# ScalarE's rounding of the phase sequences in three steps, and SELU's exponential one point behind its rectifiers

### What does this kernel compute?

```python
y = jnp.einsum('bthk,btkhd->bthd', w, xg).reshape(Bq, Tq, Cq)   # w: softmax over 31 taps
y = y.transpose(0, 2, 1) + bias[None, :, None]
z = jax.lax.conv_general_dilated(y, Wc, (1,), 'VALID', dimension_numbers=('NCH', 'OIH', 'NCH'))
z = z + bc[None, :, None]
z = jax.nn.selu(z.transpose(0, 2, 1))
return z @ W2.T + b2
...
h = _L0_tok_ref(x, ...)
h = h + _L0_attn_ref(_layernorm(h, axis=-1), ...)
h = h + _L0_ffn_ref(_layernorm(h, axis=-1), ...)
h = h + _L1_attn_ref(_layernorm(h, axis=-1), ...)
h = h + _L1_ffn_ref(_layernorm(h, axis=-1), ...)
```

### Which lines change?

The four roundings of a pair were done together at the end of step 17. They are now done two in step 17, one in step 18 and one in step 19, each with its own signal, and the two parts of the split on VectorE move from steps 18 and 19 to 19 and 20, each with a wait for the parts that it reads. SELU's exponential is an event of its own, one point behind the rectifiers; VectorE's add moves one point later too, and with it `W2_STEP`, from step 20 to 21. In the setup, where `setup_events` takes the events by chunk, the exponential still follows the rectifiers directly.

```diff
--- before.py
+++ after.py
@@ -179,8 +179,8 @@
 
 
 
-ACT_EVENTS = {"e": (0, 1), "selu": (4, 2)}
-DVE_EVENTS = {"U": (1, 1), "U1": (2, 1), "z02": (3, 1), "z13": (4, 1), "add": (4, 3)}
+ACT_EVENTS = {"e": (0, 1), "selu": (4, 2), "exp": (4, 3)}
+DVE_EVENTS = {"U": (1, 1), "U1": (2, 1), "z02": (3, 1), "z13": (4, 1), "add": (4, 4)}
 
 
 def conv_points(parity, at):
@@ -205,11 +205,12 @@
 PHASES_OF_NEXT = 30
 BANDS_AT = {first + n + LAG: (tb, n) for tb, first in MIX_FROM.items() for n in range(2 * TILES)}
 FIRST_OF = [next(n for n, w in enumerate(WORK) if w[0] * NPROD + w[1] == c) for c in range(CHUNKS)] + [len(WORK)]
-LAST_EVENT = max([p.group_at[(OC - 1, 4)] + 3 - HEAD - POINTS - STEP0 for p in (STEADY, SECOND)] + [TAIL_STEP])
+LAST_EVENT = max([p.group_at[(OC - 1, 4)] + 4 - HEAD - POINTS - STEP0 for p in (STEADY, SECOND)] + [TAIL_STEP])
 W2_STEP = LAST_EVENT + 1
 
 PHASES_AT = [2, 5, 11]
-SPLIT_AT = [TAIL_STEP + 1, TAIL_STEP + 2]
+ROUND_AT = {TAIL_STEP: (0, 1), TAIL_STEP + 1: (2,), TAIL_STEP + 2: (3,)}
+SPLIT_AT = [TAIL_STEP + 2, TAIL_STEP + 3]
 assert SPLIT_AT[-1] < STEPS - HEAD and W2_STEP < STEPS - HEAD
 
 
@@ -623,7 +624,7 @@
         selu_ready = Signal("selu_ready", OC)
         h0_ready = Signal("h0_ready", 2)
         seq_ready = Signal("y_phases_ready")
-        seq_hi_ready = Signal("y_phases_hi_ready")
+        seq_hi_ready = Signal("y_phases_hi_ready", 4)
         y_split = Signal("y_split")
         step_conv = Signal("dve_step_conv", None)
         step_seq = Signal("dve_step_phases", None)
@@ -1448,13 +1449,14 @@
                     act.activation(y32[:, parity(tb), t * TT:(t + 1) * TT], L[:, 0:TT], ACT.Identity,
                                    bias=tok_bias[:, 0:1]).then_inc(y_ready.h, 1)
 
-            def seq_round(k):
-                act.wait_ge(seq_ready.h, seq_ready.at(k, 1))
-                if not (isinstance(k, int) and k == 0):
-                    act.wait_ge(conv_done.h, conv_done.at(back(k, 1), CHUNKS))
-                for n, src in seq_of:
-                    ins = act.activation(seq_hi[:, n], src, ACT.Copy)
-                ins.then_inc(seq_hi_ready.h, 1)
+            def seq_round(k, parts):
+                if parts[0] == 0:
+                    act.wait_ge(seq_ready.h, seq_ready.at(k, 1))
+                    if not (isinstance(k, int) and k == 0):
+                        act.wait_ge(conv_done.h, conv_done.at(back(k, 1), CHUNKS))
+                for i in parts:
+                    n, src = seq_of[i]
+                    act.activation(seq_hi[:, n], src, ACT.Copy).then_inc(seq_hi_ready.h, 1)
 
             def load_filters(k, i):
 
@@ -1487,6 +1489,9 @@
                     bank = Cb[C_AT[("group", o, 0)][0]]
                     act.activation(ce, bank[:, 0:2 * PM].rearrange("p (h b m) -> p h b m", h=2, b=2), ACT.Copy)\
                         .then_inc(e_copied.h, 1)
+                elif name == "exp":
+                    act.activation(zn, zn, ACT.Exp, scale=-1.0)\
+                        .then_inc(zexp_ready.h, 1)
                 else:
                     act.wait_ge(cv_taken.h, cv_taken.at(k, 4 * o + 4))
                     if o >= 1 or not (isinstance(k, int) and k == 0):
@@ -1495,8 +1500,6 @@
                         .then_inc(zn_ready.h, 1)
                     act.wait_ge(zn_ready.h, zn_ready.at(k, o + 1))
                     act.activation(z, z, ACT.Relu, bias=conv_ba[:, o:o + 1], scale=1 / (CS * ALPHA))
-                    act.activation(zn, zn, ACT.Exp, scale=-1.0)\
-                        .then_inc(zexp_ready.h, 1)
 
             def conv_at(ro, at):
                 for ahead, p in conv_points(ro.parity, at):
@@ -1566,8 +1569,8 @@
                     if ro.tl is not None and s == 2:
                         tok_exp(ro.tl)
                     conv_at(ro, STEP0 + s)
-                    if ro.parity == 1 and ro.next_pair is not None and s == TAIL_STEP:
-                        seq_round(ro.next_pair)
+                    if ro.parity == 1 and ro.next_pair is not None and s in ROUND_AT:
+                        seq_round(ro.next_pair, ROUND_AT[s])
 
             def round_filter(i):
                 wait_filter(act, i)
@@ -1620,7 +1623,7 @@
                     store_filter(n // 2)
             round_filter(5)
             store_filter(3)
-            seq_round(0)
+            seq_round(0, range(4))
             for dst, src in layer_loads:
                 act.dma_start(ap(dst) if not isinstance(dst, bass.AP) else dst, src).then_inc(s_curw, 16)
             for i in range(LAG, CHUNKS + LAG + 2):
@@ -1646,7 +1649,7 @@
                     conv_event(0, name, o)
 
             copy_offsets(PAIRS)
-            seq_round(1)
+            seq_round(1, range(4))
             every_batch(act, iteration)
             for n in range(LATE_PARTS):
                 late(B - 1, n)
@@ -1739,8 +1742,7 @@
 
             def phases_split(k, part):
 
-                if part == 0:
-                    dve.wait_ge(seq_hi_ready.h, seq_hi_ready.at(k, 1))
+                dve.wait_ge(seq_hi_ready.h, seq_hi_ready.at(k, 3 + part))
                 for n, src in seq_of[0:3] if part == 0 else seq_of[3:]:
                     ins = dve.tensor_tensor(seq_lo[:, n], src, seq_hi[:, n], ALU.subtract)
                 if part == 1:
```

### Where does the old version spend its time?

One profiled execution on the slowest core, in us unless ns is written; L12 is line 12 of the kernel. 1 busy time (PEld: TensorE's weight loads), 2 busy tenths in 40 slices (PEclk: granted clock), 3 DMA queues, 4 the chain that ended last, 5 costly groups with the idle time before them and its releaser, 6 DMA issues.

```text
span 2206.4 us, 47550 instructions
## 1 busy us (share of the span) xinstructions
PE 1848.2 (84%) x17168; PEld 1486.0 (67%) x17168; DVE 1492.1 (68%) x4963; ACT 890.0 (40%) x2197; POOL 754.8 (34%) x630
## 2 busy tenths in 40 slices
PE   3678999999999999999999999999989877076660
PEld 2576777887788778878887878788866555044440
DVE  4785465778777877787777777777777777254440
ACT  2453544545454545453545454434435441021110
POOL 1000000005051414232332323232514336768885
PEclk9998999999999999999999999999999898587775
DMA  6773844535253434433342424143300000076765
GB/s 210 264 266 114 278 159 161 179 102 157 76 155 120 125 95 122 133 105 109 107 130 79 123 81 143 52 132 92 99 5 7 8 20 12 8 139 117 115 89 74
DMA packets 167560, 251.51 MB, mean 114 GB/s; under 512 B 67361, under 2 KB 122980, under 8 KB 166576
## 3 DMA queue, kind: packets, MB, share of 16 engines
q10 hardware_dynamic: 43656, 153.58, 21.5%
q0 software_dynamic: 56672, 51.14, 10.9%
q1 hardware_dynamic: 67016, 43.91, 7.6%
HBM read 203.03 MB, written 87.40 MB: 132 GB/s over the span
## 4 chain that ended last, share of the span: by engine, by line
PE 61%; DVE 11%; DMA 10%; issue 8%; ACT 5%; POOL 3%; ACTq 1%; SPq 0%; POOLq 0%; DVEq 0%
PE W L1028 28%; PE Cb L1028 22%; PE L L1028 5%; PE W L1201 5%; DMA odd_sum_dram<-qv 5%; DMA out<-qv 3%; POOL slots_dram L944 2%; PE L L1056 1%; DVE area_h L2073 1%; POOL odd_sum_dram L1008 1%; DMA ring<-filters_dram 1%; ACT conv_s L1494 1%; ACT area_h L1519 1%; DVE ring L2123 1%; ACT area_b L1445 1%
## 5 line engine op out<-in xcount | busy, mean ns | idle before, releaser
L1028 PE MATMUL Cb<-seq_hi,ring 128*128 128x174 f16 x4356 | 571.7, 240 | 20.1 <-DVE seq_lo L1745 10.4
L944 POOL DMA_INDIRECT slots_dram<-rows,slot_i x384 | 466.2, 1214 | 121.4 <-issue 121.4
L1028 PE MATMUL Cb<-seq_lo,ring 128*128 128x174 f16 x2178 | 505.9, 239 | 0.0
L1028 PEld LDWEIGHTS Cb<-seq_hi,ring 128*128 128x128 f16 x4356 | 385.8, 97 | 51.1 <-DVE seq_lo L1745 11.1
L932 POOL TENSOR_TENSOR rstd<-ve,minus_half 115x3 f32<-115x3 f32 x64 | 60.9, 952 | 992.2 <-DVE ve L1811 526.3
L1561 ACT ACTIVATE area_k<-W 115x345 f32<-115x345 f32 x384 | 175.6, 457 | 357.1 <-PE W L1201 355.7
L2073 DVE CUSTOM_DVE_ANT_0 area_h<-W,offsets 115x345 f32<-115x345 f32 x384 | 196.4, 513 | 103.3 <-PE W L1028 96.6
L1028 PE MATMUL W<-area_k,qv 64*115 64x345 f16 (+1 forms) x1920 | 252.4, 380 | 7.6 <-DVE area_h L1982 3.9
L1555 ACT ACTIVATE area_h<-area_h,nmax 115x345 f32<-115x345 f32 x384 | 221.7, 577 | 33.1 <-DVE nmax L2073 32.7
L1028 PEld LDWEIGHTS Cb<-seq_lo,ring 128*128 128x128 f16 x2178 | 212.4, 98 | 14.3 <-issue 0.5
L1201 PE MATMUL W<-ident,area_h 115*115 115x115 f32 x1152 | 194.9, 278 | 26.5 <-DVE nmax L2073 15.8
(11 more groups left out here) (268 smaller groups left out, 2945.0 us busy)
## 6 DMA issues: line engine op xcount, KB each, us to landing
ring<-filters_dram ACTq DMA_DIRECT2D x252, 512.0 KB, 3.9
slots_dram<-in_empty_slots POOLq DMA_DIRECT2D x8, 1544.0 KB, 14.2
area_k<-slots_dram SPq DMA_DIRECT2D x64, 193.0 KB
filters_dram<-ring ACTq DMA_DIRECT2D x24, 512.0 KB, 4.4
band<-band_dram SPq DMA_DIRECT2D x64, 189.0 KB, 2.8
filters_dram<-offsets ACTq DMA_DIRECT2D x12, 512.0 KB, 4.4
slots_dram<-rows,slot_i POOLq DMA_INDIRECT x384
x_win<-in_xpad SPq DMA_DIRECT2D x16, 252.0 KB
```

What stands on the lines that cost most here:

```text
L944: pool.indirect_dma_start(out=slots_d, out_offset=bass.IndirectOffsetOnAxis(ap=slot_i[parity(b)][:, m:m + 1], axis=0), in_=rows[parity(b)] ...
L1028: return pe.matmul(o, l, r, start=start, stop=stop)
```

### What were the times without the change?

| quantity | value |
|---|---|
| median of three runs | 2206.4 us (2204.86 to 2208.81) |
| the profiled execution's own time, and its span | 2208.2 us, 2206.4 us |
| TensorE (PE) busy | 1848.2 us (84%) |
| VectorE (DVE) busy | 1492.1 us (68%) |
| ScalarE (ACT) busy | 890.0 us (40%) |
| GpSimd (POOL) busy | 754.8 us (34%) |
| share of PE in the chain that ended last | 61% |
| share of ACT in the chain that ended last | 5% |

### Did it help?

New time over old: 1.0017, so close to no change.

| quantity | before | after |
|---|---|---|
| median of 31 runs each, taken together | 2209.14 us | 2212.83 us |
| ratio after to before, 95% interval | | 1.0017 (1.0011 to 1.0023) |
| span of the profiled execution | 2206.4 us | 2208.5 us |
| TensorE busy | 1848.2 us | 1848.7 us |
| VectorE busy | 1492.1 us | 1493.2 us |

The kernel became slower by 0.17%, 3.7 us, where 8.7 us less was forecast. One run of each kernel was far slower than the rest (5065.67 and 3116.76 us), and the ratio leaves it out. No engine has noticeably more work. So the waits have to be compared.

A forecast was written before the change was run, and what follows sets the result against it. TensorE was taken to bound most of the loop, except steps 17 to 21 of odd iterations, where ScalarE's backlog leaves it idle. 2206.4 - 8 (loop) - 0.7 (setup) gave about 2198 us, range 2190 to 2208 us.

The forecast's parts named there:

- the SELUs in the middle of a convolution: Where TensorE has matmuls to hide them, moving these SELUs was said to give about nothing.
- The term for the roundings: Odd iterations, steps 17 to 21: about 1.3 of 2.0 us idle per pair goes, 6 x 1.3 = 8 us.
- 0.77 us of SELU's exponential: Odd iterations, steps 17 to 21: taken from in front of the next attention exponential, within the 1.3 us per pair.
- The way to the other side that the prediction named: VectorE's fuller step 20 delays seven projections 1 us each, roundings gain nothing: about 2213 us; slower by over 0.2% had 0.08.
- The setup: VectorE may begin the low parts after three of four roundings, about 0.7 us sooner for the waiting TensorE.

### Why was the prediction wrong?

**The main cause of the measured outcome is the place of one VectorE add, in a part of the loop that the prediction had written off.** The loop takes a pair of batches in two iterations, an even and an odd one, and the change was aimed at steps 17 to 21 of the odd one. The prediction said that the SELUs in the middle of a convolution, which lie elsewhere, give about nothing, since TensorE has matmuls there to hide them. That step failed. In the kernel before, TensorE already waited for VectorE's score minimum (the bias of the attention exponential; until it is taken, the bank with the scores is not free for TensorE's next transpose) in 12 places, 12.1 us in all and up to 1.1 us each. In the even iterations the change moved the add of the second output block, 1.43 us on VectorE, from ahead of the previous minimum to right in front of three more operations and the minimum that TensorE waits for. That wait went from 1.07 to 2.25 us in each of six even iterations, 7.1 us in all. (The total of the waits for the minimum went from 12.1 to 22.0 us; the other 2.8 us lie in odd iterations.) With this one block's SELU left where it was, and all else changed, the kernel took 2200.57 us, ratio 0.9968 (0.9958 to 0.9977), against 1.0017 (1.0011 to 1.0023) for the whole change. With only that block's exponential on ScalarE put back and the add left late, nothing came back (1.0019, 1.0009 to 1.0028). So it is the add's place in VectorE's order, and not ScalarE's.

**The idle time brought the clock down too.** Behind the longer wait in the even iterations TensorE's granted clock fell for a stretch in some of them, and each fall shows as a jump of 1.6 us. In the profile of the changed kernel there are three, 4.8 us. Over the four profiled kernels that have the wait of 2.3 us it fell behind 12 of 24 such waits; over the three where the wait is 1.07 us, behind none of 18. So in the profiled execution the late add costs 7.1 us in waits and 4.8 us in falls, 12 us together. Putting this block's SELU back brought 12.3 us by the medians (2212.83 less 2200.57 us) and 10.8 us by the two ratios. That agrees in size; how many falls an unprofiled run has was not counted.

**The term for the roundings was sound, and a little too small.** The prediction took 1.3 us per pair from the 2.0 us of idle time in steps 17 to 20 of an odd iteration, 8 us for six. With the roundings in three steps and SELU as before, each odd iteration gains about 1.5 us, and the kernel took 2198.32 us beside 2208.83 us, ratio 0.9950 (0.9937 to 0.9962). TensorE's wait for the attention exponential fell from 9.4 to 2.7 us there, and in the whole change to 2.1 us. That this is the forecast time, 2198 us, is a coincidence: the 1.3 us had been meant for both halves of the change.

**The two parts were taken as two gains at one place, and there they do not add up.** The prediction counted 0.77 us of SELU's exponential taken from in front of an attention exponential as a further benefit. Alone that does help a little: with SELU's part only, an odd iteration gains 0.6 us. With both parts it gains 0.8 us, less than the 1.5 us of the roundings alone. For with SELU's part the last block's add and the projection come a step later: the projection then waits 0.93 us for its input in place of 0.56, and the wait for the minimum behind it is 1.43 us in place of 1.06. With the roundings in three steps and this block's SELU as before, the projection's wait is gone altogether and the wait for the minimum is 1.06 us. Six times 0.7 us is 4 us; with the last block left as it was and the rest changed, the kernel took 2206.56 us beside 2208.83 us, ratio 0.9992 (0.9983 to 1.0001), which is 6 us under the whole change: those 4 us and perhaps fewer falls of the clock (its profile has one in the even iterations in place of three).

**The way to the other side that the prediction named** was this last one: a later add before the projection, 1 us in each of seven odd iterations, with nothing gained at the roundings, 2213 us. That its time came out right within 1 us is a coincidence: the loss there is 0.7 us in six iterations, the roundings do gain, and the larger loss lies in the even iterations.

**The setup** term held: TensorE's wait for the low parts there fell from 10.4 to 9.7 us. It can't be seen in the total, since the loop's start differs by -2.5 to +3.5 us between the profiled kernels, in some with a setup of the same instructions.

The sum over the loop, from the profiles of the changed kernel and the kernel before: -1.2 us up to the first odd iteration, +7.1 us (even waits), +4.8 us (three falls of the clock), -5.0 us (the six odd iterations with roundings, one of them 0.3 us more because the kernel before had a fall of the clock in it), -0.9 us (the seventh odd iteration, which has a projection and no roundings), and -1.6 us at the starts of the odd iterations. That is +3.2 us, as the last attention units show; behind the loop 1.1 us come back, and the two spans differ by 2.1 us. The -1.6 us are a second miss of "about nothing", to the good side: four times -0.53 us, where the third block's exponential now stands behind ScalarE's copy of the first stage's output and not in front of it, so that TensorE's wait for that copy falls from 1.27 to 0.60 us, and once +0.49 us, which was not traced. The order of these rows shows this; that block was not moved by itself.

The medians are 3.7 us apart and not 2.1 because the profiled execution of the changed kernel (2210.28 us) was 2.6 us under its median and that of the kernel before 0.9 us under its own. The clock has a share in this spread: of 33 runs of the changed kernel the eight shortest (mean 2209.7 us) had a mean granted clock of 0.932, the eight longest (2216.2 us) of 0.929.

### What carries over to other kernels?

When an event is moved in a schedule that all engines walk in order, list every place where that event occurs, not only the one that the move was meant for, and look at each for the wait that already ends last there. A wait that is already in the list (here 12.1 us for VectorE's minimum) says that its releaser has no slack there: most of what is put in front of it is paid (1.19 of the add's 1.43 us), though that engine is busy for only 68% of the time. And test the parts of a combined change by themselves: here one was worth 0.5% and the other cost 0.3%, and together they made not -0.2% but +0.17%.

### What did the runs show of the hardware?

Short idle times of TensorE, 2.3 us, are at times followed by the lower clock. The changed kernel in three stretches around its wait of 2.27 us, which ends at 470.63 us (columns: length, busy time and instructions of PE, PEld, DVE, ACT, POOL, then the granted clock, the share of the DMA engines and GB/s):

```profile
468.00:472.00 4.00, 1.73 (x15) 1.26 (x14) 3.79 (x12) 0.81 (x3) 0.00 (x0) 0.99 0.00 0
472.00:476.00 4.00, 4.00 (x36) 3.96 (x34) 2.97 (x10) 1.11 (x4) 0.00 (x0) 0.58 0.02 4
476.00:480.00 4.00, 4.00 (x44) 3.62 (x43) 3.30 (x21) 0.81 (x2) 0.85 (x1) 1.00 0.77 221
```

The kernel with the second block's SELU put back, around its wait of 1.06 us:

```profile
1099.00:1101.00 2.00, 0.94 (x9) 0.76 (x8) 1.93 (x6) 0.06 (x1) 0.00 (x0) 1.00 0.00 0
1101.00:1104.00 3.00, 3.00 (x35) 2.70 (x36) 2.76 (x11) 1.46 (x4) 0.00 (x0) 1.00 0.02 5
1104.00:1107.00 3.00, 3.00 (x39) 3.00 (x38) 2.76 (x13) 1.27 (x3) 0.00 (x0) 1.00 0.55 164
```

Between 472 and 476 us the granted clock is 0.58 on average, a mixture of 1.2 and 2.4 GHz, although TensorE is busy throughout; microsecond by microsecond it is 0.50, 0.50, 0.50 and 0.83. In the second kernel it stays at 1.00. The Trainium skill, page "TensorE: Matmul & The Clock Gate", section "Part 1: The HAM clock gate", says that the gate grants one of just these two levels and sets it by how busy the engine has been recently. The trace agrees: the granted clock is 1.00 while TensorE waits and falls behind the wait, at about 472 us.

The price agrees as well. Around the fall behind the wait that ends at 1108.97 us the clock in windows of 1 us is 0.61, 0.50, 0.50 and 0.69, then 1.00 again: 1.7 us of full clock are missing, and the jump is 1.6 us.

Other waits of the seven profiles put the 12 of 24 between more and less: behind the first long wait of the loop, 2.16 to 2.17 us at about 300 us, the clock fell in six of seven, behind the waits of 1.47 to 1.48 us for the attention exponential (the kernel before and the one with SELU's part alone) in two of 12. Which single waits are followed by a fall the traces do not tell.
